# Cell attention scores as two row tiles of 64 at once, with the keys of four heads spread in one operation a step

## The chip, the cores and the metric

The kernel runs on all 8 cores of one Trainium2 chip. Each core takes 4 of the 32 sequences; there is no traffic between cores. A core has a matrix engine (PE, whose weight loads the profile lists apart as PEld), a vector engine (DVE), an engine for functions and copies (ACT), a general engine (POOL) and one that only issues transfers (SP). The engines run side by side, each through its own list in order, and wait for each other by semaphores. The metric is the device time of the slowest core, in microseconds, as a median of runs.

## What is computed

The reference has four blocks in a row on tokens x of 32 x 100 x 128: a cross attention to 1444 context tokens, the *cell* (a small graph of attention nodes), a second cross attention with a mask, and a causal attention with a mixture of 8 experts. The change touches the cell alone. It has 6 nodes with 8 heads of 16 channels:

```
for c in range(6):                       # node
    q = ew[c,0] * (nodes[in_q] @ We[eq] + be[eq])      # k, v alike, from earlier nodes
    qh, kh, vh = heads(q @ Wq[c]), heads(k @ Wk[c]), heads(v @ Wv[c])    # 8 heads of 16
    scores = einsum('bqhd,bkhd->bhqk', qh, kh) / sqrt(16)
    attn = softmax(scores)
    o = einsum('bhqk,bkhd->bqhd', attn, vh) @ Wo[c]
    nodes[c] = act_w[c] * o + q
out = layernorm(nodes[5])
```

## The kernel before, in words

The cell (`cell_ffn`) works in **steps** m = 0 to 23: node m // 4, sequence m % 4, so that neighbouring steps belong to different sequences. Everything is fp32 and transposed: 128 channels lie on the partitions, 100 tokens beside them. A step has two **units** u = 2m and 2m + 1, each with four of the eight heads.

All heads of a unit are done by one matmul (L1379). The stationary side is `qT` (128 channels x 100 queries). The moving side is `k_bd`: the keys `kT`, repeated four times and multiplied by a 0/1 pattern (`sh.head8`, 128 x 8), so that the block of head h has zeros in every row but the 16 of that head. POOL writes it, 128 x 400 for a unit (L1353, `spread_keys`), eight heads wide for a step. The result, 100 queries x 400, goes to the PSUM bank `s_ps[u % 2]`.

Behind the scores, DVE takes the maximum (L1521), ACT the exponentials, one for a head (L1470), DVE the sums and their reciprocals (L1526, L1528), POOL multiplies (L1344, `weigh`), PE turns the four probability tiles (L1387, single pass), ACT copies them to `probsT` (L1477), PE multiplies them with the values as four column tiles, each of 16 columns (L1401, "outputs"), and ACT copies both units' result to `oT` (L1482).

Around that each step has eight projections of 100 columns on PE, through three PSUM banks J0 to J2: "key", "Wk", "query", "Wq", "value", "Wv", "Wo", and "last" or "tokens" at the ends. ACT empties Wk (to `kT`, L1496) and Wq (to `qT`, scaled, L1493), DVE the others (L1538 to L1547).

The order is written out by hand: every engine runs through the same **slots** t, two for a step, unit t entering in slot t. A table (`EARLY`, `LATE`) says how many slots ahead of its step a projection comes: in even slots Wk, query, value, in odd slots Wq, Wv, Wo, key. Lags say when a unit's later stages come: EXP 0, SUM 1, TURN 2, OUT 3. In each slot PE does scores, outputs of unit t - 3, early projections, transposes of unit t - 2, late projections; ACT does its early evacuations, the copy to `oT` (even slots), the copy to `probsT` of unit t - 2, then the exponentials of unit t; DVE the maximum of unit t, sums of unit t - 1, its evacuations; POOL the spread of unit t + 1 and the weighing of unit t - 1. Waits keep it safe: scores of unit u wait for `exp_done` of unit u - 2, which used the same bank.

Of the kernel before, what the change touches and what calls it, by code (L numbers as in the profile page):

```python
# [8 lines left out]
ALU = mybir.AluOpType  # L9
# [5 lines left out]
B, S, D = 32 // CORES, 100, 128  # L15
# [208 lines left out]
def after(eng, sem, value):  # L224

    if not isinstance(value, int) or value > 0:
        eng.wait_ge(sem, value)
# [1007 lines left out]
def cell_ffn(nc, ctx, sh, cw, xs):  # L1235
# [4 lines left out]
    HEADS, SIZE = 8, D // 8  # L1240
    SCALE = float(SIZE) ** -0.5
    PART = 4
    UNITS = HEADS // PART
# [17 lines left out]
    def step_at(t, after_first):  # L1261

        m, off = divmod(t - after_first, UNITS)
        return m if off == 0 else None
# [16 lines left out]
    def unit_at(t, lag):  # L1281

        return t - lag if 0 <= t - lag < TOTAL else None

    c = ExitStack()
    with c:
        def sb(name, shape, dt=F32):
            return c.enter_context(nc.sbuf_tensor(f"cell_{name}", shape, dt))

        def sem(name):  # L1290
            return ctx.enter_context(nc.semaphore(f"cell_{name}"))
# [4 lines left out]
        def ring(name, shape, n):  # L1296
            return [sb(f"{name}{r}", shape) for r in range(n)]
# [2 lines left out]
        nodes = [ring(f"node{n}_", [D, S], B) for n in range(NN + 1)]  # L1300
        qinT = ring("qinT", [D, S], B)
        kinT, vinT, qT = ring("kinT", [D, S], 2), ring("vinT", [D, S], 2), ring("qT", [D, S], 2)
        kT, k_bd = ring("kT", [D, S], 2), ring("k_bd", [D, HEADS, S], 2)
        v = ring("v", [S, D], 3)
        neg_top = ring("neg_top", [S, PART], 2)
        probs, sums = ring("probs", [S, PART, S], RING), ring("sums", [S, PART], RING)
# [7 lines left out]
        ready = sem("ready")  # L1314
        mm = [sem(f"J{r}_mm") for r in range(3)]
        out = [sem(f"J{r}_out") for r in range(3)]
        k_ready = sem("k_ready")
        in_var, in_rstd, in_chain = sem("in_var"), sem("in_rstd"), sem("in_chain")
        out_var, out_rstd, out_chain = sem("out_var"), sem("out_rstd"), sem("out_chain")
        s_mm = sem("s_mm")  # L1320
# [13 lines left out]
        with nc.Block() as block:  # L1334
# [4 lines left out]
            @block.gpsimd  # L1339
            def _(pool):  # L1340
                def weigh(u):
                    pool.wait_ge(r_done, u + 1)
                    p = probs[u % RING][:, :, :]
                    nc.gpsimd.tensor_tensor(p, p, sums[u % RING][:, :].unsqueeze(2).to_broadcast([S, PART, S]), ALU.mult  # L1344
                                            ).then_inc(norm_done, 1)

                def spread_keys(u):

                    m, h0 = u // UNITS, u % UNITS * PART
                    if u % UNITS == 0:  # L1350
                        pool.wait_ge(out[1], use[1]["Wk", m] + 1)
                        after(pool, s_mm, (m - 1) * UNITS)
                    nc.gpsimd.tensor_tensor(k_bd[m % 2][:, h0:h0 + PART, :], kT[m % 2][:, :].unsqueeze(1).to_broadcast([D, PART, S]),  # L1353
                                            sh.head8[:, h0:h0 + PART].unsqueeze(2).to_broadcast([D, PART, S]), ALU.mult
                                            ).then_inc(k_ready, 1)

                pool.wait_ge(in_var, 1)
                ln_in.inverse_root(nc).then_inc(in_rstd, 1)
                for t in SLOTS:
                    if unit_at(t, SPREAD) is not None:  # L1360
                        spread_keys(unit_at(t, SPREAD))
                    if unit_at(t, SUM) is not None:
                        weigh(unit_at(t, SUM))
                    m = step_at(t, -1)
                    if m is not None and STEPS <= m < STEPS + B:
                        pool.wait_ge(out_var, m % B + 1)
                        ln_out.inverse_root(nc).then_inc(out_rstd, 1)
                    if t == NEXT_NORMED:
                        xs.root(nc, pool, B)

            @block.tensor
            def _(pe):
                def scores(u):
                    m, i = u // UNITS, u % UNITS
                    if i == 0:
                        pe.wait_ge(out[0], use[0]["Wq", m] + 1)
                    pe.wait_ge(k_ready, u + 1)
                    after(pe, exp_done, u - 1)
                    nc.tensor.matmul(s_ps[u % 2][0:S, 0:PART * S], qT[m % 2][:, :],  # L1379
                                     k_bd[m % 2][:, PART * i:PART * i + PART, :].rearrange("d h k -> d (h k)"),  # L1380
                                     start=True, stop=True).then_inc(s_mm, 1)

                def transposes(u):
                    pe.wait_ge(norm_done, u + 1)
# [59 lines left out]

                pe.wait_ge(cw.loaded, cw.LOADS)
                for t in SLOTS:
                    if unit_at(t, 0) is not None:
                        scores(t)
                    if unit_at(t, OUT) is not None:
                        outputs(t - OUT)  # L1450
                    for bank, what, m in products(t, EARLY):
                        product(bank, what, m)
                    if unit_at(t, TURN) is not None:
                        transposes(t - TURN)
                    for bank, what, m in products(t, LATE):
                        product(bank, what, m)
                    if t == NEXT_TURN:
                        pe.wait_ge(exp_done, TOTAL)
                        xs.turn_tokens(nc, pe, q_bank, B).then_inc(q_mm, 1)
                    if t == NEXT_PRODUCT:  # L1460
                        pe.wait_ge(q_read, 1)
                        xs.query_product(nc, q_bank, B).then_inc(q_mm, 1)

            @block.scalar
            def _(act):
# [18 lines left out]
                def take(bank, what, m):  # L1484
                    b, n = m % B, m // B
                    if what not in ("tokens", "Wq", "Wk", "last"):
                        return
                    act.wait_ge(mm[bank], use[bank][what, m] + 1)
                    if what == "tokens":
                        ins = nc.scalar.copy(nodes[0][b][:, :], J[bank][:, 0:S])  # L1490
                    if what == "Wq":
                        after(act, s_mm, (m - 1) * UNITS)
                        ins = nc.scalar.mul(qT[m % 2][:, :], J[bank][:, 0:S], SCALE)  # L1493
                    if what == "Wk":
                        after(act, k_ready, (m - 1) * UNITS)
                        ins = nc.scalar.copy(kT[m % 2][:, :], J[bank][:, 0:S])  # L1496
                    if what == "last":
                        ins = nc.scalar.copy(last[:, b, :], J[bank][0:S, 0:D])
                    ins.then_inc(out[bank], 1)
# [3 lines left out]
                for t in SLOTS:  # L1503
                    for bank, what, m in products(t, EARLY):
                        take(bank, what, m)
                    m = step_at(t, COPY_OUT)
                    if m is not None and 0 <= m < STEPS:
                        copy_out(m)
                    if unit_at(t, TURN) is not None:
                        transposed(t - TURN)  # L1510
                    if unit_at(t, EXP) is not None:
                        exponentials(t - EXP)

            @block.vector
# [780 lines left out]
```

## Time and profile before

| | |
|---|---|
| time, median of 3 runs | 702.79 us (702.15 to 737.27) |
| profiled execution, its own time | 701.21 us |
| its span, slowest of 8 cores | 699.5 us (691.8 to 699.5) |
| PE busy | 617.6 us, 88% |
| DVE busy | 462.5 us, 66% |
| ACT busy | 392.7 us, 56% |
| POOL busy | 139.2 us, 20% |
| scores of the cell (L1379) on PE | 41.0 us in 96 passes |
| spreads of the cell (L1353) on POOL | 41.0 us in 48 operations |

The span runs from the first to the last instruction of a core. The cell lies between about 235 and 368 us of it. Busy times of engines overlap and do not add up to the span; a matmul's busy time includes its way through the array, which overlaps with the next one, so an fp32 matmul shows as two rows ("passes") that overlap. "x8" in a row of the timeline means that neighbouring rows of one kind were merged: the time is from the first start to the last end. In square brackets stands how long the engine had been idle, and for whom.

### The profile page before, as it was taken

The numbers are of one execution on the slowest core, as the hardware profiler recorded it, in microseconds if no ns is written. First come the engines' busy times: TensorE is split into PE (matmuls) and PEld (weight loads), VectorE is DVE, ScalarE is ACT, GpSimd is POOL, SyncE is SP. The second block draws the span as 40 slices with busy tenths as digits, with TensorE's granted clock in tenths as the row PEclk, the third lists the DMA queues.
The fourth block names the chain that finished last, engine by engine and source line by source line (L and its number), as shares of the span: only waits on it lengthen the run. The fifth ranks groups of instructions, "written<-read, shape, count | busy, mean of one in ns | idle before, by whom it ended". The sixth has DMA issues, their size and how long they took to land. (4 is left out here: it accounts for less than half of the span.)

```text
span 699.5 us, 14459 instructions; the slowest of 8 cores (691.8 to 699.5 us)
## 1 busy us (share of the span) xinstructions
PE 617.6 (88%) x5125; PEld 373.7 (53%) x5125; DVE 462.5 (66%) x1366; ACT 392.7 (56%) x1005; POOL 139.2 (20%) x197
## 2 busy tenths in 40 slices
PE   5569999999998699999955899999999987996996
PEld 3324455555554466666631355556555545654875
DVE  4458878778783388888886777787777705554122
ACT  3403767677677377777730265666666653873341
POOL 3210101101011177677630010010000005400000
PEclk9856999999999899999975599999999996996999
DMA  5999478397596600000002113905900007000000
GB/s 133 160 200 122 79 137 113 91 113 161 135 122 124 76 3 1 1 2 1 2 1 70 27 43 98 119 5 129 119 2 1 3 1 217 24 2 0 1 1 12
DMA packets 32791, 46.37 MB, mean 66 GB/s; under 512 B 12350, under 2 KB 19654, under 8 KB 32720
## 3 DMA queue, kind: packets, MB, share of 16 engines
q1 hardware_dynamic: 30760, 44.67, 36.6%
q10 hardware_dynamic: 1960, 0.79, 0.8%
q8 instruction: 41, 0.67, 0.5%
q14 instruction: 30, 0.25, 0.2%
HBM read 34.74 MB, written 10.31 MB: 64 GB/s over the span
## 5 line engine op out<-in xcount | busy, mean ns | idle before, releaser
L904 ACT ACTIVATE x_probs<-x_exp_ps 128x400 f32<-128x400 f32 (+1 forms) x384 | 183.9, 505 | 97.2 <-PE x_exp_ps L764 90.8
L736 PE MATMUL x_max_ps<-x_k_st,x_q_st 96*100 96x512 bf16 (+1 forms) x384 | 158.5, 425 | 21.9 <-DMA x_q_st<-x_q_dram 16.5
L973 DVE CUSTOM_DVE_ANT_0 x_piece_masked<-x_max_ps,x_mask_q 100x512 bf16<-100x512 f32 (+1 forms) x192 | 118.9, 657 | 39.0 <-PE x_max_ps L736 36.0
L976 DVE TENSOR_REDUCE x_max_parts<-x_max_ps 100x1 f32<-100x512 f32 (+1 forms) x192 | 115.6, 653 | 34.2 <-PE x_max_ps L736 31.9
L764 PE MATMUL x_exp_ps<-x_q_st,x_k_st 102*128 102x200 bf16 (+1 forms) x768 | 130.4, 253 | 7.4 <-ACT x_probs L904 5.4
L764 PEld LDWEIGHTS x_exp_ps<-x_q_st,x_k_st 102*128 102x128 bf16 (+1 forms) x768 | 70.3, 100 | 65.1 <-ACT x_probs L904 21.1
L736 PEld LDWEIGHTS x_max_ps<-x_k_st,x_q_st 96*100 96x100 bf16 x384 | 49.8, 130 | 76.8 <-DVE x_max_parts L976 23.6
L778 PE MATMUL x_o_ps<-x_probs,x_v 128*18 128x200 f32 x1536 | 84.4, 336 | 1.6 <-ACT x_probs L904 1.6
L760 PE MATMUL x_exp_ps<-x_mask_k,ident_bf 128*128 128x400 bf16 x192 | 65.7, 342 | 3.7 <-ACT x_probs L904 3.7
L648 POOL TENSOR_TENSOR x_k_parts<-x_k_rest,x_k_parts 128x512 bf16<-128x512 f32 (+1 forms) x24 | 26.3, 1102 | 155.1 <-ACT x_k_parts L889 155.1
L895 ACT ACTIVATE x_q_st<-x_misc,row_side 6x400 bf16<-6x400 f32 x32 | 17.1, 580 | 64.5 <-PE x_misc L744 64.5
L1470 ACT ACTIVATE cell_probs<-cell_s_ps,cell_neg_top 100x100 f32<-100x100 f32 x192 | 50.7, 355 | 0.2 <-DVE cell_neg_top L1521 0.2
L778 PEld LDWEIGHTS x_o_ps<-x_probs,x_v 128*18 128x18 f32 x1536 | 35.6, 97 | 27.8 <-issue 15.4
L1344 POOL TENSOR_TENSOR cell_probs<-cell_probs,cell_sums 100x400 f32<-100x400 f32 x48 | 41.0, 854 | 34.4 <-DVE cell_sums L1528 34.4
L1353 POOL TENSOR_TENSOR cell_k_bd<-cell_kT,head 128x400 f32<-128x400 f32 x48 | 41.0, 855 | 4.7 <-ACT cell_kT L1496 4.7
L1379 PE MATMUL cell_s_ps<-cell_k_bd,cell_qT 128*100 128x400 f32 x96 | 41.0, 509 | 0.0
L1521 DVE TENSOR_REDUCE cell_neg_top<-cell_s_ps 100x4 f32<-100x400 f32 x48 | 27.6, 575 | 14.4 <-PE cell_s_ps L1379 14.4
L2234 DVE SCALAR_TENSOR_TENSOR moe_xi<-moe_t_ps,moe_gate,moe_xi 100x128 f32<-100x128 f32 x32 | 9.0, 344 | 40.1 <-PE moe_t_ps L2010 40.1
L760 PEld LDWEIGHTS x_exp_ps<-x_mask_k,ident_bf 128*128 128x128 bf16 x192 | 20.0, 104 | 23.1 <-ACT x_probs L904 13.8
L74 POOL TENSOR_TENSOR moe_ln_rstd<-moe_ln_var,minus_half 100x2 f32<-100x2 f32 x6 | 4.2, 700 | 137.2 <-DVE moe_ln_var L96 137.2
L74 POOL TENSOR_TENSOR x_ln_rstd<-x_ln_var,minus_half 100x1 f32<-100x1 f32 x8 | 4.4, 551 | 132.0 <-DVE x_ln_var L96 131.9
L1477 ACT COPY cell_probsT<-cell_t_ps 100x400 f32<-100x400 f32 x48 | 23.7, 493 | 11.2 <-PE cell_t_ps L1387 9.0
(253 smaller groups left out, 972.7 us busy)
## 6 DMA issues: line engine op xcount, KB each, us to landing
x_k_st<-x_k_dram SPq DMA_DIRECT2D x42, 361.0 KB, 13.4
x_k_dram<-x_k_parts SPq DMA_DIRECT2D x24, 361.0 KB, 5.6
x_ctx_raw<-in_ctx SPq DMA_DIRECT2D x8, 704.0 KB
x_k_st<-x_k_dram SPq DMA_DIRECT2D x12, 180.5 KB, 8.7
x_q_st<-x_q_dram SPq DMA_DIRECT2D x42, 50.0 KB, 2.3
moe_w<-in_L_ffn_w SPq DMA_DIRECT2D x1, 2048.0 KB, 10.2
x_q_dram<-x_q_par SPq DMA_DIRECT2D x7, 150.0 KB, 2.2
cell_Wq<-in_L_ffn_Wq SPq DMA_DIRECT2D x1, 384.0 KB
```

The costliest lines, as they stand in the source:

```text
L736: nc.tensor.matmul(max_ps[i % 3][0:S, 0:w], q_st[r][0:SPLIT, h // 2, (h % 2) * S:(h % 2) * S + S], k_st[r][0:SPLIT, h // 2, c0:c0 + w], st ...
L760: nc.tensor.matmul(out.rearrange("k (h q) -> k h q", h=4), sh.ident_bf[:, 0:k], mask_k[:, ch, :].unsqueeze(1).to_broadcast([P, 4, S]), sta ...
L764: mm = nc.tensor.matmul(out[:, t * 2 * S:(t + 1) * 2 * S], k_st[r][0:FOLD, pair0 + t, ch * P:ch * P + k], q_st[r][0:FOLD, pair0 + t, :], s ...
L778: mm = nc.tensor.matmul(o_ps[32 * tile:32 * tile + 2 * (XD + 1), f * 2 * S:(f + 1) * 2 * S], v[n % 3][:, ch, 2 * pair:2 * pair + 2, :].rea ...
L904: nc.scalar.activation(probs[i % (2 * GROUP)][0:k, :], exp_ps[i % 2][0:k, 0:4 * S], ACT.Exp, scale=SCALE).then_inc(xs.exp_out, 1)
L973: nc.vector.tensor_tensor_reduce(piece_masked[:, i % 2, 0:w], piece, mask_q[:, c0:c0 + w], 1.0, LEAST, ALU.add, ALU.max, max_parts[:, h, j ...
L976: nc.vector.tensor_reduce(max_parts[:, h, j:j + 1], piece, AX_X, ALU.max).then_inc(xs.max_out, 1)
L1344: nc.gpsimd.tensor_tensor(p, p, sums[u % RING][:, :].unsqueeze(2).to_broadcast([S, PART, S]), ALU.mult).then_inc(norm_done, 1)
L1353: nc.gpsimd.tensor_tensor(k_bd[m % 2][:, h0:h0 + PART, :], kT[m % 2][:, :].unsqueeze(1).to_broadcast([D, PART, S]), sh.head8[:, h0:h0 + PA ...
L1379: nc.tensor.matmul(s_ps[u % 2][0:S, 0:PART * S], qT[m % 2][:, :], k_bd[m % 2][:, PART * i:PART * i + PART, :].rearrange("d h k -> d (h k)" ...
L1470: ins = nc.scalar.activation(probs[u % RING][:, h, :], s_ps[u % 2][0:S, h * S:h * S + S], ACT.Exp, bias=neg_top[u % 2][:, h:h + 1], scale=1.0)
L1521: nc.vector.tensor_reduce(neg_top[u % 2][:, :], s_ps[u % 2][0:S, 0:PART * S].rearrange("q (h k) -> q h k", h=PART), AX_X, ALU.max, negate= ...
```

## The change

Rows 0 to 63 of the channels are heads 0 to 3, rows 64 to 127 are heads 4 to 7. Both halves can therefore share one `k_bd` of four blocks: block h holds head h in the upper rows and head h + 4 in the lower ones. POOL writes it once a step with a pattern `within` (128 x 4), made once from the two halves of `head8`. The scores of a step become two matmuls of 64 rows each, one on the upper and one on the lower rows, into the two banks. They stand one behind the other in the even slot, and wait for the exponentials of both units of the step before. In odd slots ACT does the exponentials ahead of the copies.

```diff
-        kT, k_bd = ring("kT", [D, S], 2), ring("k_bd", [D, HEADS, S], 2)
+        kT, k_bd = ring("kT", [D, S], 2), ring("k_bd", [D, PART, S], 2)
+        within = sb("within", [D, PART])
...
-                    m, h0 = u // UNITS, u % UNITS * PART
-                    if u % UNITS == 0:
-                        pool.wait_ge(out[1], use[1]["Wk", m] + 1)
-                        after(pool, s_mm, (m - 1) * UNITS)
-                    nc.gpsimd.tensor_tensor(k_bd[m % 2][:, h0:h0 + PART, :], kT[m % 2][:, :].unsqueeze(1).to_broadcast([D, PART, S]),
-                                            sh.head8[:, h0:h0 + PART].unsqueeze(2).to_broadcast([D, PART, S]), ALU.mult
+                def spread_keys(m):
+
+                    pool.wait_ge(out[1], use[1]["Wk", m] + 1)
+                    after(pool, s_mm, (m - 1) * UNITS)
+                    nc.gpsimd.tensor_tensor(k_bd[m % 2][:, :, :], kT[m % 2][:, :].unsqueeze(1).to_broadcast([D, PART, S]),
+                                            within[:, :].unsqueeze(2).to_broadcast([D, PART, S]), ALU.mult
                                             ).then_inc(k_ready, 1)
+
+                nc.gpsimd.tensor_tensor(within[:, :], sh.head8[:, 0:PART], sh.head8[:, PART:HEADS], ALU.add).then_inc(within_set, 1)
+                pool.wait_ge(within_set, 1)
...
-                def scores(u):
-                    m, i = u // UNITS, u % UNITS
-                    if i == 0:
-                        pe.wait_ge(out[0], use[0]["Wq", m] + 1)
-                    pe.wait_ge(k_ready, u + 1)
-                    after(pe, exp_done, u - 1)
-                    nc.tensor.matmul(s_ps[u % 2][0:S, 0:PART * S], qT[m % 2][:, :],
-                                     k_bd[m % 2][:, PART * i:PART * i + PART, :].rearrange("d h k -> d (h k)"),
-                                     start=True, stop=True).then_inc(s_mm, 1)
+                def scores(m):
+
+                    pe.wait_ge(out[0], use[0]["Wq", m] + 1)
+                    pe.wait_ge(k_ready, m + 1)
+                    after(pe, exp_done, m * UNITS)
+                    rows = PART * SIZE
+                    for i in range(UNITS):
+                        nc.tensor.matmul(s_ps[i][0:S, 0:PART * S], qT[m % 2][rows * i:rows * (i + 1), :],
+                                         k_bd[m % 2][rows * i:rows * (i + 1), :, :].rearrange("d h k -> d (h k)"),
+                                         start=True, stop=True).then_inc(s_mm, 1)
...
+                    if t % UNITS == 1 and unit_at(t, EXP) is not None:
+                        exponentials(t - EXP)
                     m = step_at(t, COPY_OUT)
                     if m is not None and 0 <= m < STEPS:
                         copy_out(m)
                     if unit_at(t, TURN) is not None:
                         transposed(t - TURN)
-                    if unit_at(t, EXP) is not None:
+                    if t % UNITS == 0 and unit_at(t, EXP) is not None:
                         exponentials(t - EXP)
```

The loops over slots on PE and POOL now call `scores` and `spread_keys` once a step, and the wait ahead of the copy to `kT` counts steps (`k_ready` m - 1) where it counted units.

PE's list over one step in the steady part, before (L1379 scores, L1401 outputs, L1412 and L1439 projections, L1387 transposes, L1426 Wo):

```order
L1379 MATMUL cell_s_ps<-cell_k_bd,cell_qT 100x400
L1401 MATMUL cell_o_ps<-cell_probsT,cell_v 16x100 x4
L1412 MATMUL cell_J<-cell_kinT,cell_Wk 128x100
L1412 MATMUL cell_J<-cell_node_0,cell_we 128x100
L1387 MATMUL cell_t_ps<-ident,cell_probs 100x100 x4
L1412 MATMUL cell_J<-cell_node_0,cell_we 128x100
L1379 MATMUL cell_s_ps<-cell_k_bd,cell_qT 100x400
L1401 MATMUL cell_o_ps<-cell_probsT,cell_v 16x100 x4
L1412 MATMUL cell_J<-cell_qinT,cell_Wq 128x100
L1439 MATMUL cell_J<-cell_Wv,cell_vinT 100x128
L1387 MATMUL cell_t_ps<-ident,cell_probs 100x100 x4
L1426 MATMUL cell_J<-cell_oT,cell_Wo 128x100 x2
```

And the same step with the change (line numbers are 3 higher):

```order
L1382 MATMUL cell_s_ps<-cell_k_bd,cell_qT 100x400 x2
L1404 MATMUL cell_o_ps<-cell_probsT,cell_v 16x100 x4
L1415 MATMUL cell_J<-cell_kinT,cell_Wk 128x100
L1415 MATMUL cell_J<-cell_node_0,cell_we 128x100
L1390 MATMUL cell_t_ps<-ident,cell_probs 100x100 x4
L1415 MATMUL cell_J<-cell_node_0,cell_we 128x100
L1404 MATMUL cell_o_ps<-cell_probsT,cell_v 16x100 x4
L1415 MATMUL cell_J<-cell_qinT,cell_Wq 128x100
L1442 MATMUL cell_J<-cell_Wv,cell_vinT 100x128
L1390 MATMUL cell_t_ps<-ident,cell_probs 100x100 x4
L1429 MATMUL cell_J<-cell_oT,cell_Wo 128x100 x2
```

The scores of the odd half moved up by one slot, ahead of the even slot's outputs; the rest of PE's list keeps its order.

ACT's list over one step, before (L1496 `kT`, L1482 `oT`, L1477 `probsT`, L1470 exponentials, L1493 `qT`):

```order
L1496 COPY cell_kT<-cell_J 128x100
L1482 COPY cell_oT<-cell_o_ps 128x200
L1477 COPY cell_probsT<-cell_t_ps 100x400
L1470 ACTIVATE cell_probs<-cell_s_ps,cell_neg_top 100x100 x4
L1493 ACTIVATE cell_qT<-cell_J 128x100
L1477 COPY cell_probsT<-cell_t_ps 100x400
L1470 ACTIVATE cell_probs<-cell_s_ps,cell_neg_top 100x100 x4
```

And with the change:

```order
L1499 COPY cell_kT<-cell_J 128x100
L1485 COPY cell_oT<-cell_o_ps 128x200
L1480 COPY cell_probsT<-cell_t_ps 100x400
L1473 ACTIVATE cell_probs<-cell_s_ps,cell_neg_top 100x100 x4
L1496 ACTIVATE cell_qT<-cell_J 128x100
L1473 ACTIVATE cell_probs<-cell_s_ps,cell_neg_top 100x100 x4
L1480 COPY cell_probsT<-cell_t_ps 100x400
```

In the odd slot, the last two rows have changed places.

## Rows read from the trace of the kernel before

**Rows 1.** windows of two stretches: each engine's busy us (rows), PEclk, DMA share, GB/s

```profile
280.00:300.00 20.00, 20.00 (x185) 13.66 (x183) 16.69 (x48) 15.27 (x56) 13.69 (x17) 1.00 0.01 2
560.00:580.00 20.00, 14.98 (x166) 7.63 (x164) 2.82 (x11) 10.24 (x23) 0.00 (x0) 1.00 0.00 1
```

**Rows 2.** lines, 260 to 345 us: count | busy us, mean ns | idle before, releaser

```profile
L1353 POOL TENSOR_TENSOR cell_k_bd<-cell_kT,head 128x400 f32<-128x400 f32 x36 | 30.8, 855 | 0.0
...
L1379 PE MATMUL cell_s_ps<-cell_k_bd,cell_qT 128*100 128x400 f32 x71 | 29.8, 500 | 0.0
...
L1521 DVE TENSOR_REDUCE cell_neg_top<-cell_s_ps 100x4 f32<-100x400 f32 x36 | 20.7, 575 | 10.4 <-PE cell_s_ps L1379 10.4
```

**Rows 3.** timeline, one step on PE: start us, us, engine, line, operation, count [idle <- releaser]

```profile
290.02 0.84 PE L1379 MATMUL cell_s_ps<-cell_k_bd,cell_qT 128*100 128x400 f32 x2
...
290.78 0.13 PEld L1401 LDWEIGHTS cell_o_ps<-cell_probsT,cell_v 100*16 100x16 f32 x8 [0.59 <-DVE cell_vinT L1547]
...
291.08 0.30 PEld L1412 LDWEIGHTS cell_J<-cell_qinT,cell_Wq 128*128 128x128 f32 x2 [0.17 <-issue]
...
293.40 0.13 PEld L1401 LDWEIGHTS cell_o_ps<-cell_probsT,cell_v 100*16 100x16 f32 x8 [0.59 <-issue]
...
293.70 0.30 PEld L1412 LDWEIGHTS cell_J<-cell_kinT,cell_Wk 128*128 128x128 f32 x2 [0.17 <-issue]
...
294.79 0.84 PE L1379 MATMUL cell_s_ps<-cell_k_bd,cell_qT 128*100 128x400 f32 x2
```

**Rows 4.** timeline, the cell's first steps and its last even unit's scores

```profile
236.28 0.54 POOL L74 TENSOR_TENSOR cell_ln_in_rstd<-cell_ln_in_var,minus_half 100x1 f32<-100x1 f32 x1 [14.49 <-DVE cell_ln_in_var L96]
...
241.13 1.40 PE L1379 MATMUL cell_s_ps<-cell_k_bd,cell_qT 128*100 128x400 f32 x2
...
243.75 0.37 DVE L1547 TENSOR_SCALAR cell_vinT<-cell_J,cell_ew,cell_be 128x100 f32<-128x100 f32 x1
...
249.65 0.84 PE L1379 MATMUL cell_s_ps<-cell_k_bd,cell_qT 128*100 128x400 f32 x2
...
349.73 0.84 PE L1379 MATMUL cell_s_ps<-cell_k_bd,cell_qT 128*100 128x400 f32 x2
```

**Rows 5.** timeline, hops from ACT to PE: a start after one wait, one after three

```profile
244.55 0.26 ACT L1493 ACTIVATE cell_qT<-cell_J 128x100 f32<-128x100 f32 x1 [0.32 <-PE cell_J L1412]
...
244.85 0.92 PE L1379 MATMUL cell_s_ps<-cell_k_bd,cell_qT 128*100 128x400 f32 x2
...
355.38 0.49 ACT L1477 COPY cell_probsT<-cell_t_ps 100x400 f32<-100x400 f32 x1
...
355.99 0.16 PEld L1401 LDWEIGHTS cell_o_ps<-cell_probsT,cell_v 100*16 100x16 f32 x8 [0.85 <-issue]
```

**Rows 6.** page's groups, then timeline: fp32 column tiles of the first cross attention

```profile
L778 PE MATMUL x_o_ps<-x_probs,x_v 128*18 128x200 f32 x1536 | 84.4, 336 | 1.6 <-ACT x_probs L904 1.6
...
230.46 0.88 PE L778 MATMUL x_o_ps<-x_probs,x_v 128*18 128x200 f32 x16 [0.86 <-ACT x_probs L904]
```

**Rows 7.** timeline, the same step on ACT

```profile
291.58 0.26 ACT L1493 ACTIVATE cell_qT<-cell_J 128x100 f32<-128x100 f32 x1
...
292.54 1.06 ACT L1470 ACTIVATE cell_probs<-cell_s_ps,cell_neg_top 100x100 f32<-100x100 f32 x4
...
294.20 0.24 ACT L1496 COPY cell_kT<-cell_J 128x100 f32<-128x100 f32 x1 [0.61 <-PE cell_J L1412]
...
294.34 0.33 ACT L1482 COPY cell_oT<-cell_o_ps 128x200 f32<-128x200 f32 x1
...
294.77 0.49 ACT L1477 COPY cell_probsT<-cell_t_ps 100x400 f32<-100x400 f32 x1
...
295.16 1.05 ACT L1470 ACTIVATE cell_probs<-cell_s_ps,cell_neg_top 100x100 f32<-100x100 f32 x4
```

**Rows 8.** timeline, DVE's even slot, first and last instruction

```profile
288.74 0.57 DVE L1521 TENSOR_REDUCE cell_neg_top<-cell_s_ps 100x4 f32<-100x400 f32 x1 [0.28 <-PE cell_s_ps L1379]
...
290.22 0.38 DVE L1547 TENSOR_SCALAR cell_vinT<-cell_J,cell_ew,cell_be 128x100 f32<-128x100 f32 x1
```

## What to expect, worked out before the run

> **What bounds the kernel now.** I read the windows first: in 280 to 300 us of the cell stage PE is busy for all of 20.00 us, DVE for 16.69, ACT for 15.27, POOL for 13.69, at the full granted clock of 1.00 [rows 1]. Then the lines of the stage: DVE waits only for PE's scores (10.4 us in 36 waits, 0.29 each), while POOL spreads the keys with no idle time ahead of it (0.855 each) [rows 2]. So PE sets the pace, and POOL is slack. Then the timeline of one step: the first scores of neighbouring steps start at 290.02 and 294.79, a period of 4.77 us [rows 3], 24 steps in all; over the stage, from 249.65 to 349.73, it is 100.08 / 21 = 4.77 [rows 4]. A scores matmul is two fp32 passes of 400 columns: 0.84 from the first start to the last end, 0.50 for one [rows 2, 3], so a pass occupies the array for 0.34 and ends 0.16 later.
>
> **PE.** The change takes two of the four passes of a step off the array if both row tiles run at once: minus 0.68. It adds a change of tiling ahead of the scores. The change behind them is seen: the stream ends at 290.02 + 0.68 = 290.70 and the column-tiled outputs load weights at 290.78, 0.08 later [rows 3]. Behind such a gap the weights are not loaded in advance; that costs the scores 0.92 against 0.84, again 0.08 [rows 3, 5]. PE's own work per step becomes 4.77 - 0.68 + 0.16 = 4.25.
>
> **Do the tiles run at once?** No row of this trace has two row tiles. Bounds: side by side, as one (0.34 for two passes); in turn, 0.68. The nearest row is the fp32 column tiles of the cross attention: 16 passes in 0.88 us, where one takes 0.336 and ends 0.16 after its stream, so 0.17 of stream each [rows 6]. In turn that would be 2.8 us; 4 x 0.17 + 0.16 = 0.84 fits four abreast, each tile's second pass behind its own first. I take side by side.
>
> A rule speaks against it. The Trainium skill, "TensorE: Matmul & The Clock Gate", Part 3 (what overlaps and what doesn't), has matmuls start and end strictly in program order. If the passes stand in the queue as A1, A2, B1, B2, B1 could start only with A2, and the pair would take three passes, 1.02 instead of 0.68. The row of the column tiles speaks against this reading; the sum by it is the second rival's.
>
> **The wait that is added.** Call T the weight load of scores(m). Both banks are now taken at once, so scores(m) waits for the exponentials of unit 2m-1; before, a unit waited for the one two back. Behind that wait all of PE is queued, and PE's next products are what ACT needs to reach the next exponentials. This closes a loop:
> - last exponential to weight load, where PE's instruction carries three waits, as the scores do: 355.38 + 0.49 = 355.87 to 355.99, 0.12 [rows 5];
> - scores: 0.08 for weights, 0.68 of stream, 0.08 to the outputs: 0.84;
> - outputs to the Wk load: 293.40 to 293.70, 0.30; from there to ACT's copy of the turned probabilities, 294.77: 1.07 [rows 3, 7];
> - that copy 0.49, the wait of PE's next outputs, again with three waits, 0.12, those outputs to the Wq load 0.30 (290.78 to 291.08) [rows 3, 7];
> - Wq load to ACT's qT, 291.58: 0.50; qT to the next ACT instruction 0.14 (as kT to oT, 294.20 to 294.34); four exponentials 1.06 [rows 7].
>
> The sum is 0.12 + 0.84 + 0.30 + 1.07 + 0.49 + 0.12 + 0.30 + 0.50 + 0.14 + 1.06 = **4.94 us a step**, 0.17 above 4.77. It binds because it is longer than PE's 4.25. In it ACT is not late by itself: from the copy's start to the end of the even half's exponentials is 0.39 + 1.05 = 1.44 [rows 7], while qT comes 1.41 after it. DVE is in time: the odd half's maximum ends at T + 0.96 (scores and hop) + 1.86 (maximum to the end of value, 288.74 to 290.60) + 0.57 = T + 3.4, and its exponentials start at T + 3.76 [rows 8].
>
> **What costs nothing.** POOL's 24 spreads less: it has 0.855 more room a step, under waits for sums; were the remaining spread late, that is 0.86 a step at most. ACT's exponentials before the copy of the odd half: the copy then ends about T + 0.4 of the next step, and PE's outputs that read it come at T + 0.84; without that cover up to 0.49 a step. The one operation that makes `within`: about 0.54, as the nearest small POOL row, in which POOL had been idle for 14.49 us [rows 4]; uncovered, 0.54 once. The smaller key buffer and the other counts on semaphores: no instruction.
>
> **The start and the sum.** Scores 0 start as before (241.13). Its odd half's maximum now waits for DVE's value row: 243.75 + 0.37 = 244.12, + 0.57 + a hop = 244.70, exponentials to 245.76, + 0.12: T1 = 245.88, where the second step's scores started at 244.85 (both loads unprepared) [rows 4, 5]: +1.03. Step 1 has no outputs in its first slot: 4.94 - 0.30 = 4.64, against 249.65 - 0.08 - 244.85 = 4.72: -0.08. Then 21 steps at +0.17: +3.6. After the last scores, unit 46 follows as before and unit 47 keeps its slot on DVE: 0. Together **+4.6 us**: 701.21 + 4.6 = 705.8 by the profiled execution, which is 1.6 under the median of 702.79; by that 707.4. I take 706.5.
>
> **Unknown sizes.** A wait hop between 0.04 (where one wait is met last: 244.55 + 0.26 = 244.81 to 244.85) and 0.12, at two places in 23 steps: down to -3.7 us [rows 5]. qT to exponentials between 0.14 and its whole 0.26: up to +2.8. The second tile's weights behind the first's, 0.08 more: +1.8. So this case spans 702.8 to 711.
>
> **Rivals.**
> 1. PE's freed time comes back, because the exponentials are done when PE arrives: period 4.25, 22 x (4.25 - 4.77) = -11.4 and a start near +1: 691. For it: DVE, ACT and POOL need only 16.69, 15.27 and 13.69 of 20 us. Against it: the loop above, in which no engine is full and each waits for the other. Chance 0.09.
> 2. Three passes: the second tile's first pass starts only with the first tile's second. 0.34 more on the loop in 23 steps, +7.8, and about 0.7 at the start, where the pass is slower: 714.5 to 715. Against it the column tiles [rows 6]. Chance 0.09.
> 3. The tiles run in turn, the change not doing what it says: 0.68 more in 23 steps, +15.6, and some 0.7 more at the first scores, which took 1.40 there [rows 4]: 706.5 + 16.3 = 723, slower by 3%. It would cross 2% (14 us) from 0.41 us added to the loop. For it: not one row here has row tiles. Against: column tiles of the same type. Chance 0.08.
> 4. PE idles 14% of a step (4.25 of 4.94) and the granted clock falls to its lower level. Against it: at 14.98 of 20 us busy it was granted 1.00 [rows 1]. Every pass would double, far over 730. Chance 0.02.
>
> **The numbers.** The forecast (slower by under 1%) has 0.72. About 2% (14 us) is what a measurement of this kernel can tell from no change. Faster by that needs under 688.7: only the far end of rival 1, 0.02. Slower needs over 716.8: rivals 3 and 4 and an edge of 2, 0.11. Within: 0.87. The range takes the forecast's case and rival 2: 702 to 716; left out are rivals 1, 3 and 4, 0.19.
>
> **What would show it.** Right: two scores rows of one pair that start within 0.02 us of each other and end within 0.9; a period near 4.94; a wait of PE's scores for ACT's exponentials of about 0.3 (4.94 less the rest of PE's path) and one of PE's odd-slot outputs for ACT's copy of about 0.5; DVE's idle time larger; POOL with half of its spread rows. Wrong: pairs that start 0.34 or 0.68 apart; no wait of the scores for ACT and a period near 4.3; or an ACT row that starts late for a maximum, where I have 0.36 to spare.

## The result, and the profile after

The changed kernel takes 712.72 us in the median of 6 runs (711.83 to 722.87); against the kernel before the ratio is **1.0163, 95% interval 1.0143 to 1.0184**, some 11.4 us slower. The forecast was 706.5, slower by 4 to 5. The time lies in the range, the size of the loss does not: it is two and a half times the one forecast. In many executions of the later sets a pair of cores ran at a lower clock outside the cell too and took some 8 to 10 us more, whatever the kernel, so those kernels are judged by the cell's own rows first.

Two stretches of the changed kernel's slowest core, as windows (busy us of PE, weight loads, DVE, ACT, POOL, then the granted clock):

```profile
core 1: us, PE busy (x) PEld busy (x) DVE busy (x) ACT busy (x) POOL busy (x), PEclk, DMA share, GB/s
280.00:300.00 20.00, 17.67 (x176) 12.87 (x177) 15.65 (x46) 13.97 (x53) 10.11 (x13) 1.00 0.00 1
241.00:260.00 19.00, 17.15 (x107) 11.81 (x106) 12.01 (x33) 9.64 (x37) 6.79 (x9) 0.65 0.01 1
```

The first answers to [rows 1]: PE went from 20.00 to 17.67 of 20 us busy, so the change freed PE as meant, and nothing else filled up. The second is new: at the cell's start the granted clock is 0.65 on average. It is 0.50 (1.2 GHz, the lower of its two levels) up to 254.3 us, and 1.00 (2.4 GHz) behind it. The kernel before shows 0.97 in the same window of its slowest core:

```profile
241.00:260.00 19.00, 18.52 (x146) 12.13 (x148) 15.12 (x42) 13.43 (x50) 11.92 (x15) 0.97 0.01 3
```

One step on PE, the timeline that answers to [rows 3], and the same step on ACT, to [rows 7]:

```profile
287.17 0.28 PEld L1382 LDWEIGHTS cell_s_ps<-cell_k_bd,cell_qT 64*100 64x100 f32 x4 [0.26 <-issue]
...
287.20 0.92 PE L1382 MATMUL cell_s_ps<-cell_k_bd,cell_qT 64*100 64x400 f32 x4
288.05 0.36 PE L1404 MATMUL cell_o_ps<-cell_probsT,cell_v 100*16 100x100 f32 x8
288.34 0.47 PE L1415 MATMUL cell_J<-cell_kinT,cell_Wk 128*128 128x100 f32 x2
...
290.05 0.36 PE L1404 MATMUL cell_o_ps<-cell_probsT,cell_v 100*16 100x100 f32 x8 [0.45 <-DVE cell_vinT L1552]
290.35 0.47 PE L1415 MATMUL cell_J<-cell_qinT,cell_Wq 128*128 128x100 f32 x2
...
292.19 0.58 PE L1382 MATMUL cell_s_ps<-cell_k_bd,cell_qT 64*100 64x400 f32 x2
```

```profile
286.01 1.04 ACT L1473 ACTIVATE cell_probs<-cell_s_ps,cell_neg_top 100x100 f32<-100x100 f32 x4
...
289.42 0.49 ACT L1480 COPY cell_probsT<-cell_t_ps 100x400 f32<-100x400 f32 x1
...
290.85 0.25 ACT L1496 ACTIVATE cell_qT<-cell_J 128x100 f32<-128x100 f32 x1
291.00 1.04 ACT L1473 ACTIVATE cell_probs<-cell_s_ps,cell_neg_top 100x100 f32<-100x100 f32 x4
```

All four passes of a pair lie within 0.92 us, where two took 0.84, and the first passes of both tiles together (the last PE row, cut off by the window's end) within 0.58, little more than the 0.50 of one: the tiles run side by side. Scores follow scores after 292.19 - 287.20 = 4.99 us. The scores' weights are loaded 0.12 us behind the last exponential (287.05 to 287.17), and PE's odd-slot outputs stand idle for 0.45 us ahead of 290.05; the row names DVE's value row as releaser, but what ends just ahead is ACT's copy of 289.42 + 0.49. That is the forecast loop.

The cell's first scores, in the timeline of PE, answer to [rows 4]:

```profile
237.79 1.66 PE L1382 MATMUL cell_s_ps<-cell_k_bd,cell_qT 64*100 64x400 f32 x4
...
243.55 1.66 PE L1382 MATMUL cell_s_ps<-cell_k_bd,cell_qT 64*100 64x400 f32 x4 [0.57 <-ACT cell_probs L1473]
```

By the starts of all 24 pairs, the periods from there are 5.76, 7.09, 6.63 and then 4.99. The kernel before had 3.73, 4.79 and then 4.78. From the first to the last even unit's scores it took 349.73 - 241.13 = 108.6 us [rows 4]; the changed kernel takes 119.2 on this core. Of the 10.6 us, 23 x 0.22 = 5.1 are the period, the rest the first three steps, at the lower clock. Core by core the clock is at 0.50 for 14 to 31 us around the cell's start (7 to 10 before).

### The profile page after: what moved, and what is told of

It reads as the page before. It is cut to its first block and busy times, and to the rows that moved or that the text cites. A ratio compares the mean times of both kernels' runs of the same rounds, so it can differ in the third digit from the quotient of the medians.

```text
span 714.5 us, 14414 instructions; the slowest of 8 cores (702.3 to 714.5 us)
## 1 busy us (share of the span) xinstructions
PE 619.6 (87%) x5125; PEld 378.3 (53%) x5125; DVE 462.0 (65%) x1366; ACT 389.3 (54%) x1005; POOL 119.8 (17%) x174
## 5 line engine op out<-in xcount | busy, mean ns | idle before, releaser
L1531 DVE TENSOR_REDUCE cell_sums<-cell_probs 100x4 f32<-100x400 f32 x48 | 27.1, 564 | 9.1 <-ACT cell_probs L1473 9.1
L1415 PE MATMUL cell_J<-cell_node,cell_we 128*128 128x100 f32 x144 | 30.4, 299 | 0.4 <-ACT cell_node L1493 0.4
L709 PE MATMUL x_prep_ps<-cross_w,x_ctxT 128*128 128x128 f32 (+1 forms) x160 | 23.3, 287 | 7.8 <-DVE x_k_rest L1018 7.6
L2015 PEld LDWEIGHTS moe_t_ps<-moe_w,moe_act_h 128*100 128x100 f32 x256 | 28.8, 167 | 2.2 <-issue 1.2
L2015 PE MATMUL moe_t_ps<-moe_w,moe_act_h 128*100 128x128 f32 x256 | 29.1, 273 | 0.0
```

The lines of the kernel that those rows point to most:

```text
L1415: return nc.tensor.matmul(to[:, 0:S], lhsT, rhs, start=True, stop=True)
L2015: ins = nc.tensor.matmul(y_ps[e % 2][0:S, b * D:b * D + D], act_h[(e % 2) * FT + t][:, b * S:b * S + S], w2[:, e, t, :], start=(t == 0), s ...
```

## The experiments

Two questions: does the loop make the 4.99, and why does the clock stay low at the start? All periods are from scores to scores in the steady part. The third column is how long the clock was at 0.50 around the cell's start, from the shortest to the longest of the eight cores of one profile; up to 3.3 us of a stretch lie ahead of the cell's first product. What each kernel is stands below the table:

| kernel | period, us | clock at 0.50, us | ratio to before |
|---|---|---|---|
| before | 4.77 | 7 to 10 | 1 |
| changed | 4.99 | 14 to 31 | 1.016 (1.014 to 1.018) |
| e1_warm | 4.99 | 7 to 10 on seven, 41 on one | 1.014 (1.011 to 1.017) |
| e2_full_rows | 5.62 | 7 to 10 | 1.032 (1.031 to 1.034) |
| e3_unit_tiles | 9.35 (at 0.50) | the whole cell, on all eight | 1.150 (1.148 to 1.152) |
| e4_copies_first | 5.80, or 8.49 at 0.50 | 24 to the whole cell | 782 to 802 us |
| e5_reordered | 4.56 | 17 to 21 | 1.001 (0.993 to 1.009) |
| e6_reordered_kept | 4.56 | 0 on four, 10 to 14 on four | 0.999 (0.992 to 1.005) |
| e7_before_kept | 4.77 | 0 or 3 | 0.999 (0.994 to 1.004) |
| e8_kept | 4.99 | 0 to 27 | 1.018 (1.011 to 1.025) |
| e9_unit_full_product | 5.81 | 7 to 10 on five, 24 to 27 on three | 1.044 (1.034 to 1.053) |
| e10_unit_product_first | 5.81, then 5.11 | 7 to 17 | 718 to 741 us |
| e11_reordered_full_rows | 5.23 | 7 to 14 | 1.030 (1.019 to 1.042) |
| e12_reordered_woken | 4.56 | 0 to 10 | 0.998 (0.990 to 1.006) |
| e13_reordered_filled | 4.56 | 0 on all eight | **0.994 (0.992 to 0.996)** |
| e14_unit_half_product | 10.72, or 5.81 at 1.00 | the whole cell on six, 58 and 195 | 841 to 862 us |
| e15_before_filled | 4.77 | 0 on all eight | 0.998 (0.996 to 0.999) |

### Is it the clock? Extra products ahead of the first steps

```diff
+                def warm(n):
+                    for _ in range(n):
+                        nc.tensor.matmul(s_ps[1][:, 0:400], cw.we[:, 0, :],
+                                         cw.we[:, 0:4, :].rearrange("i e o -> i (e o)")[:, 0:400], start=True, stop=True)
...
                     if what == "Wk":
+                        if m == 0:
+                            warm(2)
```

**e1_warm.** 

> The changed kernel with two extra products of full height, 128 rows by 400 columns in fp32, into a score bank ahead of step 0's Wk product, where TensorE waits 0.79 us in the changed kernel's trace; they compute nothing that is used. Clock theory: of the 11.4 us lost, about 5 are the period (23 steps of 4.99 for 4.77 us) and about 5 the first four steps, which the changed kernel runs at the granted clock of 0.50 (10 to 31 us of it from core to core, 7 to 10 before). Then the extra products bring the clock up within about 10 us of the stage's start, the first periods go from 5.7, 7.1, 6.6 to 5.0 to 5.7 us, the steady period stays 4.99, and the time is 707 to 711 us with their own 1 to 3 us paid. Rival, chain theory: the first steps are long because of what waits for what, whatever the clock. Then the first periods stay and the time is 714 to 716 us.

Two cores of one profile, core 1 and core 0, 241 to 260 us:

```profile
241.00:260.00 19.00, 15.45 (x144) 10.81 (x144) 14.27 (x41) 12.28 (x47) 9.00 (x11) 1.00 0.01 2
...
241.00:260.00 19.00, 17.80 (x86) 11.77 (x86) 10.02 (x27) 8.32 (x32) 5.89 (x7) 0.50 0.01 1
```

On seven cores the periods became 4.37, 5.10, 4.99; on core 0 they were 5.76, 7.10, 8.09, 8.09, 5.86, and it set the profiled time. The program and its waits are the same on both cores, the clock differs and the periods with it: chain theory falls. The time, 712 us, missed the 707 to 711 expected (1.014 for 1.016), for two reasons: the slowest core counts, and the products stood behind a wait, so that the first scores came 7.5 us and more behind the cell's start instead of 5.7.

**e8_kept** and **e7_before_kept** put such products into PE's gaps at the end of the cross attention ahead of the cell, and one ahead of step 0's Wk. `keep` multiplies 128 rows by the given number of columns into a bank that nothing reads then, in the first cross attention alone:

```diff
                 values(hi - 1, VALUES - 1)
+                keep(400)
                 out_transpose(hi - 1)
+                keep(400, 200)
                 out_back(hi - 1)
+                keep(100)
                 out_product(hi - 1)
+                keep(400)
```

> The changed kernel as it is, with the same extra products ahead of the cell. Clock theory: the stretch at 0.50 is gone or 7 us at most on every core, first to last scores falls from 119.2 us (the slowest core of the changed kernel's trace) to about 114.5, that is 23 steps of 4.99, and the start loses its extra 1 us: 706 to 708.5 us, so that the lock step's own price, about 5 us, is what is left of the 11.4. Rival, chain theory: 711 to 714 us.

> Control: the kernel before, with the same extra products ahead of the cell. Clock theory: before has its clock at 0.50 for only 7 to 10 us at the cell's start, so there is little to win: the wait from the cell's start to the first scores falls from 5.3 to about 4.3 us, the first steps by under 1 us, time 700 to 702 us. Rival, chain theory: 702 to 704 us.

e8 missed, at 717 us where 706 to 708.5 were expected: on seven of its eight cores the clock held for 2 to 4 us of the cell and then fell after all, for 3 to 27 us. In the control it fell on six, and came back after 3 us; its first scores did not come earlier (5.1 to 6.4 us behind the cell's start, 5.5 before, 4.3 expected). The two kernels differ in the form of the scores, not in what precedes them, which turned the question: what about these scores lets the clock stay low?

### Tiles undone, lock step undone, ACT's order undone

Each kernel undoes one part of the change and keeps the others:

- e2: two scores of 128 rows with keys spread eight heads wide, one behind the other;
- e3: a score of 64 rows alone in each slot, behind the exponentials of two units ago, and ACT's old order;
- e4: ACT's old order alone.

**e2_full_rows.** 

> The changed kernel with the row tiles alone undone: keys spread eight heads wide in two operations, two scores of 128 rows one behind the other, still both at the even slot behind both exponentials. Loop theory: the second score ends some 0.67 us later than its tile does now (a 128-row score keeps TensorE 0.67 us), all of it in the loop, so the period is 5.6 to 5.7 us and the time 727 to 730 us. Rival, the tiles are worth nothing (they run in turn): period 4.99, time 712 to 714 us. On the clock at the start: if the half-height tiles are what keeps it low, the stretch at 0.50 is as short as in the kernel before, 7 to 10 us on every core; if it is TensorE's gaps, it stays 20 us or more.

The window at the cell's start, slowest core:

```profile
241.00:260.00 19.00, 15.89 (x104) 10.97 (x104) 11.96 (x33) 9.85 (x38) 10.22 (x13) 0.95 0.03 4
```

Period 5.62, 0.63 longer: the tiles are worth about what was expected (time 725.6 us, a little under the 727 to 730), and the clock is up as early as before, 0.95 here for 0.65. So at the start it is the row tiles that keep it low.

**e4_copies_first.** 

> The changed kernel with ScalarE's order alone undone: the odd unit's exponentials again behind the copy of the transposed probabilities. Loop theory: that copy ends at 292.43 in the changed kernel's trace and the exponentials (1.05 us) then end 0.8 to 1.3 us later than now, so the period is 5.7 to 6.0 us and the time 729 to 736 us. Rival, the order on ScalarE does not bind: period 4.99, time 712 to 714 us.

Period 5.80 wherever the clock is at 1.00: the order on ACT binds, by 0.81. The time was far worse than forecast, since on five of eight cores the clock was at 0.50 for 89 us and more, at 8.49 us a step. Nothing but the order on ACT had changed.

**e3_unit_tiles.** 

> The changed kernel with the lock step alone undone: each half's score is still a 64-row tile against four-head keys from one GpSimd operation, but is issued alone in its own slot, waits as before for the exponentials of two units ago, and ScalarE's order is that of the kernel before. Lock theory: the longer period comes from the two scores waiting for both exponentials, so the period is 4.75 to 4.85 us and the time 702 to 706 us. Rival, tile theory: turning TensorE to row tiles and back costs it, now twice a step; then the period is 5.0 to 5.2 us and the time 708 to 715 us. On the clock: if 64-row tiles keep it low the stretch at 0.50 is 20 us or more here too, else 7 to 10.

Both theories missed by a hundred microseconds. A window of e3, and then the same of e4's core 6 and core 1:

```profile
300.00:320.00 20.00, 20.00 (x95) 13.12 (x94) 9.01 (x24) 7.93 (x29) 6.34 (x8) 0.50 0.00 1
```

```profile
300.00:320.00 20.00, 18.48 (x104) 12.48 (x103) 9.30 (x25) 8.24 (x31) 5.03 (x6) 0.50 0.00 1
...
300.00:320.00 20.00, 15.07 (x150) 10.74 (x151) 12.86 (x36) 11.62 (x44) 7.94 (x10) 1.00 0.00 1
```

PE busy for 20.00 of 20 us at 0.50, and for 15.07 at 1.00: PE's busy time does not tell which clock it gets. From 260 us on PE shows no idle time on e3's slowest core, and all eight cores keep the lower clock through the cell. So the new theory: while the scores are of half height, the clock stays where it is for long.

### Is it the height?

Into e3, which showed no PE time left, I put one more product a step. e10 has `and m < 6` behind `i == 0`; e14 takes `cw.we[0:rows, ...]`, 64 rows, on both sides:

```diff
                     after(pe, exp_done, u - 1)
+                    if i == 0:
+                        nc.tensor.matmul(s_ps[i][:, 0:400], cw.we[:, 0, :],
+                                         cw.we[:, 0:4, :].rearrange("i e o -> i (e o)")[:, 0:400], start=True, stop=True)
```

**e9_unit_full_product.** 

> The run with half-height scores issued one by one (e3_unit_tiles), which had its clock at 0.50 through the whole cell while TensorE was busy 20.00 of 20 us, plus one extra product of full height (128 rows by 400 columns, nothing uses it) ahead of each step's first score: more work for an engine that has no idle time. Height theory: it is the half-height tiles that let the clock stay down, so the extra product brings it up within 7 to 20 us on every core, the period falls from 9.35 to 5.4 to 5.8 us (4.77 of the kernel before, 0.67 for the extra product, and the turns to row tiles) and the time from 808 to 718 to 727 us. Rival, gap theory (TensorE's idle time or the order keeps the clock down): it stays at 0.50, and the extra 1.3 to 1.9 us a step make it 838 to 850 us.

**e14_unit_half_product.** 

> The twin of e9_unit_full_product: half-height scores one by one, and ahead of each step's first score an extra product of 400 columns (nothing uses it), but on 64 rows instead of 128. Height theory: half-height work doesn't bring the clock up, it stays at 0.50 on most cores for most of the cell, the period is the 9.35 us of the run without the product plus 1.3 to 1.9, and the time 835 to 855 us. Rival, amount theory: any extra product of 400 columns brings the clock up as the one of 128 rows did, and the time is 725 to 740 us.

The extra product and the scores behind it, in the timelines of e9 and of e14, and then a window of e9 and one of e14, core 5 of each:

```profile
300.34 0.86 PE L1383 MATMUL cell_s_ps<-cell_we 128*128 128x400 f32 x2
301.13 0.91 PE L1386 MATMUL cell_s_ps<-cell_k_bd,cell_qT 64*100 64x400 f32 x2
```

```profile
304.31 1.70 PE L1384 MATMUL cell_s_ps<-cell_we 64*128 64x400 f32 x2
305.81 1.54 PE L1386 MATMUL cell_s_ps<-cell_k_bd,cell_qT 64*100 64x400 f32 x2
```

```profile
300.00:320.00 20.00, 20.00 (x157) 12.11 (x157) 12.73 (x37) 12.14 (x44) 8.34 (x10) 1.00 0.01 2
```

```profile
300.00:320.00 20.00, 20.00 (x90) 12.44 (x89) 7.98 (x21) 6.12 (x23) 3.92 (x5) 0.50 0.00 1
```

The same 400 columns, the same place, PE full in both. With 128 rows the clock came up on all cores, three of them later than expected, and the kernel with *more* work took 733 to 739 us instead of 808 (718 to 727 expected). With 64 rows it stayed at 0.50 through the cell on six cores, came up after 58 and 195 us on the two others, and the time was 841. So the number of columns does not decide, and the rows matter.

That the height of a product decides by itself is not shown. The changed kernel, e4 and e3 do the same products in a step, all their scores on 64 rows; at 0.50 a step takes them 8.09, 8.49 and 9.35 us. The first got its clock back on every core (after 14 to 31 us), the second on six of eight (24 to 137 us), the third on none. A rival therefore stands, which no run here separates: what counts may be how much of the array is at work over time, to which a product on 64 rows adds half of what the same product on 128 rows adds.

**e10_unit_product_first.** 

> The same with the extra product in the first six steps only. Height theory, with a clock that stays up once it is up: after the first steps the period is that of half-height scores one by one at the full clock, which prices the lock step: 4.75 to 4.9 us if the lock step alone made the changed kernel's 4.99, 5.0 to 5.2 us if turning TensorE to row tiles and back costs it as much; time 704 to 714 us. Rival: half-height scores one by one can't hold the clock either, it falls again behind the sixth step, and the time is 790 us or more.

Once up, the clock stayed up behind the sixth step. The time, 718 to 741 us, was above the 704 to 714 expected. At 1.00 half-height scores one by one have a period of 2.79 + 2.32 = 5.11 us, PE full: 0.34 over 4.77 for two turns to row tiles and back, 0.17 each. So the lock step is not the worse way to use row tiles; issued singly they cost more.

### Is the 4.99 the loop, and is there a faster kernel?

The new order of a step, even slot | odd slot:

```
 PE    scores, outputs(odd), Wk, query, transposes, value | Wq, key, Wv, transposes, Wo, outputs(even)
 ACT   copy to oT, kT, exponentials(2m), probsT | qT, exponentials(2m+1), probsT
 DVE   sums, maximum(2m), maximum(2m+1), query, value | sums, key, Wv, Wo
```

**e5_reordered.** 

> The changed kernel, row tiles and all, with the order inside a step rearranged so that the loop behind its 4.99 us is cut: TensorE issues the outputs of the even unit last in the odd slot and the key product ahead of Wv, VectorE takes the sums ahead of the maxima and both maxima in the even slot, ScalarE takes the exponentials ahead of the copy of the transposed probabilities in both slots. Loop theory: outputs and the copy of the transposed probabilities (0.49, 0.12 and 0.30 us) leave the way from one scores to the next; what is left is TensorE's own work, 17.67 us in 20, 4.4 us a step, so the period is 4.5 to 4.7 us, 23 steps of some 0.4 less than now: 700 to 706 us while the first steps still run at the granted clock of 0.50 on some core. Rival, the row tiles themselves hold the step up: period 4.9 to 5.0, time 711 to 714 us.

**e11_reordered_full_rows.** 

> Control for the rearranged step (4.56 us, TensorE busy 19.80 of 20 us): the same order with the row tiles undone, two scores of 128 rows one behind the other and keys eight heads wide in two operations. If the tiles are what gives the room: TensorE's work a step is 4.5 plus about 0.65, period 5.1 to 5.3 us, time 710 to 716 us, with the clock at 0.50 for only 7 to 10 us at the start. Rival, the order alone is the gain and the tiles add nothing: period 4.5 to 4.77, time 697 to 702 us.

e5's window, then e11's:

```profile
300.00:320.00 20.00, 19.84 (x198) 14.05 (x194) 17.26 (x49) 14.49 (x57) 11.40 (x14) 1.00 0.01 2
```

```profile
300.00:320.00 20.00, 20.00 (x167) 13.64 (x166) 15.58 (x44) 13.28 (x52) 13.00 (x16) 1.00 0.01 2
```

Same tiles, same work, another order: 4.56, PE nearly full. The loop made the 4.99. Without the tiles the same order takes 5.23 (724 to 731 us, 710 to 716 expected), so the tiles are worth 0.67 a step here. That is slower than the 4.77 before, so the new order has a price of its own. Part of it shows in e5's rows on PE: behind the query product and behind Wv the next product starts 0.43 and 0.40 us later (301.49 to 301.92, 302.44 to 302.84), where such rows follow each other after 0.22 in the kernel before; a busy time that counts a matmul's way through the array hides waits as short as these. Yet e5 is no faster than before as a whole: its clock is at 0.50 for 17 to 21 us on every core, and two steps of 5.8 and 6.1 to 6.5 eat the gain.

**e6_reordered_kept**, **e12_reordered_woken** and **e13_reordered_filled** add extra products to it: e6 those of e8, e12 also one behind the scores of steps 0 and 1, and e13 instead further ones ahead of the waits of step 0. e15 is the kernel before with the products of e13. `fill` is `warm` with the given numbers of columns:

```diff
                     to = J[bank]
+                    if m == 0:
+                        fill(*{"key": (100,), "Wk": (400, 200), "Wq": (200,)}.get(what, ()))
                     after(pe, out[bank], use[bank][what, m])
```

> The rearranged step together with extra products of full height (128 rows, 100 to 400 columns, nothing uses them) in TensorE's gaps at the end of the cross attention before the cell, where it waits four times 0.5 to 1.3 us and the granted clock falls from 1.00 to 0.50, and one ahead of step 0's Wk. Clock theory: the clock no longer falls, or is up again by step 1, on every core; then 23 steps of 4.5 to 4.7 us begin at once and the time is 695 to 699 us, below both kernels. Rival, chain theory: the extra products change nothing but their own time: 700 to 708 us as the rearranged step alone.

> The rearranged step with the extra products ahead of the cell (e6_reordered_kept), and one more of full height behind the scores of steps 0 and 1, where the run without them saw the clock fall some 5 us into the cell on half of the cores and stay at 0.50 for 14 us. Height theory: on every core the clock is at 0.50 for 7 us at most, first to last scores take 104.4 to 106 us everywhere (108.9 in the kernel before), and the time is 697 to 700 us against some 702 for undisturbed runs of before. Rival: the extra products don't reach the slowest core, 701 to 703 us.

> The rearranged step with row tiles and the extra products ahead of the cell, and now further extra products of full height in TensorE's gaps of the cell's own start, queued so that they run while it waits for step 0's first results (100 columns ahead of key, 400 and 200 ahead of Wk, 200 ahead of Wq); in e6_reordered_kept the one product there stood behind the wait and came late. Height theory: the clock stays at 1.00 through the start on most cores, first to last scores take 104.4 us there (108.9 in the kernel before), first scores come 4.3 to 4.8 us behind the cell's start (5.3), and undisturbed runs take 696 to 699 us, below undisturbed runs of both kernels. Rival: a core whose clock falls all the same sets the time, 700 to 703 us.

> Control: the kernel before with the same extra products. It had its clock at 0.50 for 7 to 10 us only, in a start that waits for other engines more than for TensorE: 700 to 702.5 us in undisturbed runs, so that what e13_reordered_filled gains beyond it belongs to the rearranged row-tile step. Rival: the whole gain of e13_reordered_filled is the clock's, and this one is as fast, 696 to 699 us.

e6 held the clock on four cores of eight (104.4 us from first to last scores there, 107.6 where it fell for 14 us); e12's products cost the first steps what they gave (5.0 to 6.9 us). Neither moved the time, some 702 us for both (695 to 699 and 697 to 700 expected). e13's window at the cell's start, slowest core:

```profile
241.00:260.00 19.00, 17.29 (x152) 11.51 (x151) 16.02 (x45) 12.76 (x50) 9.71 (x12) 1.00 0.01 3
```

Clock 1.00 on all eight, 104.4 us from first to last scores, 697.33 us: a ratio of 0.994 or 4.1 us, the fastest of all, below both kernels. The control with the same products gains 1.5 us by its ratio, so some 2.6 of the 4.1 us belong to the rearranged row-tile step; from first to last scores the control takes 108.1.

## Why the prediction was right and where it was wrong

**PE and the tiles: right on the overlap.** The tiles run side by side; the two rivals with three passes or tiles in turn fall: the four passes of a pair start at 287.20, 287.21, 287.59 and 287.62. The Trainium skill, "TensorE: Matmul & The Clock Gate", Part 3 (The mechanism), has matmuls start and end strictly in program order; the trace agrees only if the passes are taken as A1, B1, A2, B2, since both first passes together last 0.58 us. Turning there and back was put at 0.16; e10 gives 0.17. PE's own 4.25 us a step was reached by no kernel; e5, with the loop cut and the short waits named above, came to 4.56.

**The loop: right in mechanism, 0.05 short.** Hop 0.12, scores to outputs 0.88 (0.84 forecast), 0.30, 1.07, 0.49, 0.12, 0.32 (0.30), 0.50, 0.15 (0.14), exponentials 1.04: 4.99. The way through ACT alone is as long to within 0.01: its even half's exponentials end at 290.86, qT starts at 290.85. The prediction had 1.44 against 1.41 there and called ACT in time; it was a tie. e5 cut the loop and got 4.56. Over the 20 steps behind the start the miss is 1.0 us.

**Rival 1 (PE's freed time comes back): fell**, as argued. e5 shows what it lacked, an order without the loop.

**The start: the step that failed.** "The start and the sum" put scores 0 to scores 1 at +1.03, step 1 at -0.08 and step 2 at +0.17. Measured on the slowest core: 257.28 - 237.79 = 19.49 for these three steps against 254.43 - 241.13 = 13.30, so +6.2 where +1.1 was forecast. The working took durations at 1.00 from step 1 on, since in the kernel before the clock was up by then. The reason stood in rival 4, which set the granted clock against busy time and dismissed it by 14.98 of 20 us busy at 1.00 [rows 1]. That row is true and does not bear on the question: e3 was busy for 20.00 at 0.50. Nor did rival 4 come true as it stood: in the steady part, which it spoke of, the changed kernel's clock is 1.00 with PE busy for 17.67 of 20 us. The Trainium skill, "TensorE: Matmul & The Clock Gate", Part 1 (What's actually happening), has the clock set by how busy PE has been recently; read as the profile's busy time, e3 and e14 contradict it. The Trainium skill, "TensorE: Matmul & The Clock Gate", Part 4 (PE-mode transpose), says that transposes don't count as busy in the same way. No run here shows that of transposes; that products of half height count for less is a guess by likeness.

**The sum.** 4.6 forecast, + 5.1 at the start, + 1.0 in the loop = 10.7, against 10.6 from first to last scores and 11.4 in the time. Two smaller terms were put at nothing. The first scores start 5.68 us behind the cell's first product (5.48 before), +0.2; their weights were loaded 0.16 us ahead of them before and are not now. And behind the last scores the cell takes longer: DVE's last row that reads its result ends 376.16 - 357.01 = 19.15 us after their start, 368.20 - 349.73 = 18.47 before, +0.7, where the prediction had 0. Which wait makes it was not traced. With both, the two slowest cores differ by 11.5.

**What stays open.** Why the clock of the changed kernel is low for 14 us on one core and 31 on another; e9 had such late cores as well, and in e1 one core stayed low for 41 us with the extra products. And whether the height of the products counts or the share of the array that is at work.

## What to carry to other kernels

Row tiles that halve PE's time for a product also halve the height of what PE streams, and at a stage's start that left the clock down here: read the granted clock of the first microseconds apart from the steady part, and try to fill PE's gaps there with full-height work, as e13 did. Before merging two halves of a step, add up the loop from one merged instruction to the next through all engines; if it is longer than the engine's own work, rearrange the order first, or the time saved turns into a wait.

## What was not expected of the hardware

- PE was granted 0.50 through 214 us, from the first scores to the last, on all eight cores, though on the slowest it was busy without a gap from 260 us on (e3); one more full-height product a step brought it to 1.00 and the kernel from 808 to 733 to 739 us.
- The same product on 64 rows instead of 128 did not on six of eight cores: 841 us.
- Once up, the clock stayed up though all scores were of half height (e10, 5.11 us a step for 18 steps).
